# Attention values in one tile of nine columns a head instead of padded copies, TensorE's steps unrolled, expert tiles one step later

## The diff under test

The values of all heads and tokens are kept in one tile, `v_aug` of 16 token tiles by 16 heads of nine columns (eight values and a 1) and 23 columns of zeros at the end. ScalarE writes the projected values there, GpSimd adds the bias in place once (eight token tiles before the scatters, eight after them), and `attend` reads 32 columns from a head's first on, so that the columns behind its nine are those of the heads that follow. Rows 9 to 31 of each group of output rows then hold numbers that nothing reads. `place_v` and `next_values` are gone. TensorE's steps 16 to 47 are written out; the loops of the other engines stay. `MOE_FIRST` is 14 instead of 13.

```diff
@@ -65,6 +65,8 @@
 EXT = 4 * P
 NEAR = 3 * P
 VROW = 32
+VW = DK + 1
+VCOLS = HEADS * VW + VROW - VW
 QSCALE = float(1.0 / DK ** 0.5)
 LN_EPS = 1e-5
 
@@ -79,7 +81,7 @@
 GV = 2 * DFF
 BIASES = GV + D
 ETILES = (TOK * TOPK + EXPERTS * (P - 1)) // P
-MOE_FIRST = 13
+MOE_FIRST = 14
 LOOP = (2, 6)
 
 
@@ -188,8 +190,8 @@
         twos = sb("twos", [P, P], BF16)
         k_aug = sb("k_aug", [P, HG, SEQ], BF16)
         q_aug = sb("q_aug", [P, HG, SEQ], BF16)
-        v_all = sb("v_all", [P, TILES, D])
-        v_aug = sb("v_aug", [P, BLOCKS, HG, VROW])
+        v_aug = sb("v_aug", [P, TILES, VCOLS])
+        v_heads = v_aug[:, :, 0:HEADS * VW].rearrange("p t (h d) -> p t h d", d=VW)
         probs = sb("probs", [P, 2 * HG, 2 * CHUNK])
         o_tok = sb("o_tok", [P, CHUNK // 32, 32])
         o_rcp = sb("o_rcp", [P, CHUNK // 32])
@@ -572,7 +574,7 @@
             pool.memset(v_aug[:], 0.0).then_inc(pool_chain, 1)
             chain[0] += 2
             pool.wait_ge(pool_chain, chain[0])
-            pool.memset(v_aug[:, :, :, DK:DK + 1], 1.0).then_inc(pool_chain, 1)
+            pool.memset(v_heads[:, :, :, DK:DK + 1], 1.0).then_inc(pool_chain, 1)
             chain[0] += 1
 
             def split_rest(n):
@@ -603,24 +605,17 @@
                     pool.tensor_tensor(okc[:, 7:8], okc[:, 6:7], okc[:, 6:7], ALU.mult)
                     pool.partition_all_reduce(all_max, run_max, P, bass.bass_isa.ReduceOp.max).then_inc(gen_total, 1)
 
-            def place_v(it, jp):
-
-                b, hg = it // NHG, it % NHG
-                src = v_all[:, ds(b * BLOCKS + 2 * jp, 2), ds(hg * HG * DK, HG * DK)].rearrange("p j (h d) -> p j h d", d=DK)
-                bias = bv_sb[:, ds(hg * HG * DK, HG * DK)].rearrange("p (h d) -> p h d", d=DK)
-                for j2 in range(2):
-                    pool.tensor_tensor(v_aug[:, 2 * jp + j2, :, 0:DK], src[:, j2], bias, ALU.add).then_inc(v_placed, 1)
-
-            def next_values(it, jp):
-
-
-                pool.wait_ge(pv_done, it * GROUPS + PAIRS + jp + 1)
-                place_v(it + 1, jp)
+            def add_value_bias(n):
+
+                dst = v_heads[:, CT * n:CT * (n + 1), :, 0:DK]
+                bias = bv_sb[:].rearrange("p (h d) -> p h d", d=DK)
+                pool.wait_ge(v_saved, n + 1)
+                for t in range(CT):
+                    pool.tensor_tensor(dst[:, t], dst[:, t], bias, ALU.add).then_inc(v_placed, 1)
 
             pool.wait_ge(ld_bv, 16)
-            pool.wait_ge(v_saved, HALVES)
-            for jp in range(PAIRS):
-                place_v(0, jp)
+            for n in range(HALVES):
+                add_value_bias(n)
 
             pool.memset(b3_sb[:].rearrange("p e f -> p (e f)").bitcast(F32), 0.0).then_inc(b3_clear, 1)
             pool.wait_ge(b3_ready, 3)
@@ -635,7 +630,8 @@
                     for k in range(TOPK):
                         pool.indirect_dma_start(out=xslot_dram, out_offset=bass.IndirectOffsetOnAxis(ap=slot[:, k, t:t + 1], axis=0),
                                                 in_=xn[:, t, :], in_offset=None).then_inc(scattered, 16)
-                next_values(0, jp)
+            for n in range(HALVES, NCH):
+                add_value_bias(n)
 
             pool.wait_ge(ld_bo, 16)
             for n in range(NCH):
@@ -658,15 +654,9 @@
 
             def step(it, g):
                 m = tile_of(it, g)
-                if g == 0:
-                    next_values(it - 1, PAIRS - 1)
-                if g > PAIRS:
-                    next_values(it, g - PAIRS - 1)
                 if going(m, 0):
                     hidden(m, g)
 
-
-            pool.wait_ge(v_saved, NCH)
             for s in range(GROUPS + 1, LOOP[0] * GROUPS):
                 step(s // GROUPS, s % GROUPS)
             with pool.Fori(*LOOP) as it:
@@ -678,7 +668,6 @@
             for r in range(RING):
                 pool.wait_ge(y_stored[r], 16 * (1 + len(range(r, ETILES, RING))))
             for n in range(NCH):
-                next_values(ITERS - 2, n)
                 for t in range(CT * n, CT * (n + 1)):
                     for k in range(TOPK):
                         pool.indirect_dma_start(out=y_tok[:, k, t, :], out_offset=None, in_=yslot_dram,
@@ -739,7 +728,7 @@
             def save_v(n, bank):
 
                 act.wait_ge(v_ready, n + 1)
-                act.activation(v_all[:, CT * n:CT * (n + 1), :], ps[:, bank, :].rearrange("p (t d) -> p t d", d=D),
+                act.activation(v_heads[:, CT * n:CT * (n + 1), :, 0:DK], ps[:, bank, :].rearrange("p (t h d) -> p t h d", h=HEADS, d=DK),
                                ACT.Copy).then_inc(v_saved, 1)
 
             for n in range(HALVES):
@@ -1298,14 +1287,16 @@
                 c, jp = g // PAIRS, g % PAIRS
                 if j2 == 0:
                     pe.wait_ge(probs_ready, it * BANKS + (g + 1) * 2 * HG)
-                    if c == 0:
-                        pe.wait_ge(v_placed, (it * PAIRS + jp + 1) * 2)
-                    if jp == 0 and not (isinstance(it, int) and it == 0):
+                    if g == 0 and it % NHG == 0:
+                        pe.wait_ge(v_placed, (it // NHG + 1) * BLOCKS)
+                    if jp == 0 and it > 0:
 
                         pe.wait_ge(pv_saved, (it - 1) * HALVES + c + 1)
                 j = 2 * jp + j2
+                b, hg = it // NHG, it % NHG
                 for h in range(HG):
-                    last = mm(ps[32 * h:32 * h + VROW, PV_BANKS[c], :], v_aug[:, j, h, :],
+                    at = (hg * HG + h) * VW
+                    last = mm(ps[32 * h:32 * h + VROW, PV_BANKS[c], :], v_aug[:, b * BLOCKS + j, at:at + VROW],
                               probs[:, (g % 2) * HG + h, j2 * CHUNK:(j2 + 1) * CHUNK],
                               start=(j == 0), stop=(j == BLOCKS - 1), tile_position=(0, 32 * h))
                 if j2 == 1:
@@ -1422,11 +1413,8 @@
 
                     pe.wait_ge(slots_ready, 1)
                     project_v(HALVES + g - V_GROUP, V_BANKS[g - V_GROUP])
-            for g in range(GROUPS):
-                step(1, g)
-            with pe.Fori(*LOOP) as it:
-                for g in range(GROUPS):
-                    step(it, g)
+            for s in range(GROUPS, LOOP[1] * GROUPS):
+                step(s // GROUPS, s % GROUPS)
             pe.wait_ge(ld_wo, 16)
             for s in range(LOOP[1] * GROUPS, ITERS * GROUPS):
                 it, g = s // GROUPS, s % GROUPS
```

## The program it belongs to

```python
def layer(x):                       # x: (2, 1024, 128) f32
    xn = layernorm(x)
    return x + attention(xn) + experts(xn)

def attention(x):                   # 16 heads of 8
    q, k, v = split(x @ W_qkv + b_qkv)
    scores = einsum('bihd,bjhd->bhij', q, k) / sqrt(8)
    scores = scores + rel_bias[clip(i - j + 128, 0, 256)]
    attn = softmax(scores)          # over j, 1024 keys
    return einsum('bhij,bjhd->bihd', attn, v).reshape(B, S, D) @ W_out + b_out

def experts(x):                     # 8 experts, the best 2 of each token, D_FF 256
    topv, topi = top_k(x @ Wg.T, 2)
    w = softmax(topv)
    return sum over k of w[k] * ((silu(x @ W1[e] + b1[e]) * (x @ W2[e] + b2[e])) @ W3[e] + b3[e]),  e = topi[k]
```

## The kernel as it stood

| what | value |
| --- | --- |
| time, median of 3 runs | 388.28 us (387.66 to 388.86) |
| span of the profiled execution | 387.1 us |
| instructions | 8962 |
| PE busy | 356.9 us (92%), 2308 instructions |
| ACT busy | 301.9 us (78%) |
| DVE busy | 250.6 us (65%) |
| POOL busy | 190.5 us (49%) |

### One profiled run, no edit

One profiled execution on the slowest core, in us unless ns is written; L12 is line 12 of the kernel. 1 busy time (PEld: TensorE's weight loads), 2 busy tenths in 40 slices (PEclk: granted clock), 3 DMA queues, 4 the chain that ended last, 5 costly groups with the idle time before them and its releaser, 6 DMA issues.

```text
span 387.1 us, 8962 instructions
## 1 busy us (share of the span) xinstructions
PE 356.9 (92%) x2308; PEld 158.7 (41%) x2346; DVE 250.6 (65%) x699; ACT 301.9 (78%) x524; POOL 190.5 (49%) x291
## 2 busy tenths in 40 slices
PE   5788999998499999999999999999999999998796
PEld 5456423222034545454444545444444543421133
DVE  7997765781058833886268833886268834786386
ACT  1556788897278888888788888888888888899481
POOL 8436206777834344544454344543454342777720
PEclk9989999999799999999999999999999999999899
DMA  6665997251233424424244434424243202233201
GB/s 161 130 196 156 290 331 242 79 178 54 64 99 107 116 75 92 141 72 124 65 121 108 111 80 109 118 72 129 64 120 108 76 16 65 77 98 102 54 22 54
DMA packets 47480, 43.34 MB, mean 112 GB/s; under 512 B 5861, under 2 KB 41253, under 8 KB 47309
## 3 DMA queue, kind: packets, MB, share of 16 engines
q1 hardware_dynamic: 44493, 38.16, 35.2%
q0 software_dynamic: 2048, 4.20, 3.6%
q10 hardware_dynamic: 912, 0.66, 0.8%
HBM read 31.09 MB, written 12.10 MB: 112 GB/s over the span
## 4 chain that ended last, share of the span: by engine, by line
PE 66%; POOL 15%; DVE 9%; issue 6%; ACT 3%; POOLq 0%; ACTq 0%; DVEq 0%
PE ps L1308 25%; PE ps L1397 23%; PE ps L1340 9%; POOL xslot_dram L636 8%; POOL xn_cols L684 6%; PE ps L1354 4%; ACT probs L778 3%; DVE xn L846 2%; PE ps L1329 1%; DVE probs L903 1%; POOL v_aug L612 1%; PE ps L1212 1%; DVE st L824 1%; DVE ps L957 1%; PE ps L1206 1%
## 5 line engine op out<-in xcount | busy, mean ns | idle before, releaser
L778 ACT ACTIVATE probs<-ps 128x512 f32<-128x512 f32 x384 | 204.9, 604 | 33.4 <-DVE ps L957 24.9
L1397 PE MATMUL ps<-q_aug,k_aug 128*128 128x512 bf16 x475 | 145.8, 386 | 7.1 <-ACT probs L778 2.4
L1308 PE MATMUL ps<-probs,v_aug 128*32 128x512 f32 x1024 | 138.6, 614 | 11.2 <-POOL v_aug L612 10.5
L957 DVE SCALAR_TENSOR_TENSOR ps<-ps,ndelta,toep 128x256 f32<-128x256 f32 (+2 forms) x160 | 74.6, 513 | 46.7 <-PE ps L1397 45.7
L1397 PEld LDWEIGHTS ps<-q_aug,k_aug 128*128 128x128 bf16 x512 | 40.9, 98 | 132.7 <-ACT probs L778 90.8
L782 ACT ACTIVATE probs<-ps 128x1024 f32<-128x1024 f32 x64 | 64.2, 1023 | 25.0 <-PE ps L1397 24.2
L957 DVE SCALAR_TENSOR_TENSOR ps<-ps,toep 128x384 f32<-128x384 f32 (+2 forms) x160 | 65.5, 451 | 26.7 <-PE ps L1397 26.1
L650 POOL TENSOR_TENSOR room<-room,gv_sb 128x256 f32<-128x256 f32 x39 | 28.7, 736 | 58.2 <-ACT room L786 57.7
L612 POOL TENSOR_TENSOR v_aug<-v_all,bv_sb 128x32 f32<-128x32 f32 (+1 forms) x64 | 15.1, 260 | 63.4 <-PE ps L1308 61.3
L1308 PEld LDWEIGHTS ps<-probs,v_aug 128*32 128x32 f32 x1024 | 20.5, 108 | 61.3 <-issue 57.7
L636 POOL DMA_INDIRECT xslot_dram<-xn,slot x32 | 31.3, 977 | 27.9 <-DVE slot L1017 18.8
(11 more groups left out here) (139 smaller groups left out, 240.4 us busy)
## 6 DMA issues: line engine op xcount, KB each, us to landing
w_ring<-in_w_t SPq DMA_DIRECT2D x39, 256.0 KB, 2.8
q_aug<-parts_dram SPq DMA_DIRECT2D x144, 32.0 KB
k_aug<-parts_dram SPq DMA_DIRECT2D x48, 96.0 KB
toep<-ext_dram SPq DMA_DIRECT2D x4, 768.0 KB, 7.9
parts_dram<-room SPq DMA_DIRECT2D x8, 384.0 KB, 3.1
yslot_dram<-ytok SPq DMA_DIRECT2D x43, 64.0 KB, 1.7
xslot_dram<-hid SPq DMA_DIRECT2D x1, 2496.0 KB, 11.1
room<-xslot_dram SPq DMA_DIRECT2D x39, 64.0 KB, 2.1
```

Source lines behind the costliest of these rows:

```text
L778: act.activation(p[:, j2 * CHUNK:(j2 + 1) * CHUNK], ps[:, 2 * (h % 2) + j2, :], ACT.Exp, scale=QSCALE).then_inc(probs_ready, 1)
L957: last = dve.scalar_tensor_tensor(s, s, less, table, ALU.add, ALU.add)
L1308: last = mm(ps[32 * h:32 * h + VROW, PV_BANKS[c], :], v_aug[:, j, h, :], probs[:, (g % 2) * HG + h, j2 * CHUNK:(j2 + 1) * CHUNK], start=(j ...
L1397: mm(ps[:, 2 * (h % 2) + j2, :], k_aug[:, h, j * P:(j + 1) * P], q_aug[:, h, c * CHUNK:(c + 1) * CHUNK], start=True, stop=True).then_inc(s ...
```

## On the chip

Change in run time: +1.4%.

The changed kernel took 393.52 us (median of 4 runs, 392.87 to 394.07) against 387.97 us (387.13 to 388.86) for the kernel before on the same chip: ratio 1.0145, 95% interval 1.0123 to 1.0168. It is slower by 1.5%, where 381.5 us was forecast. The span of its profiled execution is 390.9 us; in every run of every kernel here whose span is known the time of an execution stands 1.9 to 2.1 us above its span.

The account below looks back on a forecast made before the run. Prediction: waits end in GpSimd's queue and, between its stalls, on TensorE, which bounds the steps; VectorE sets the pace after the third lot. 388.3 - 7.4 + 0.6 = 381.5 us, between 378.0 and 385.5.

Parts of the forecast that it names:

- The wait of TensorE for copies goes, and the first tile is turned at step 14 near 105.3 us: At step 12 TensorE's 5.43 us wait behind GpSimd's 32 scatters goes; step 14 comes 8.7 us earlier than 114.0.
- From there on every step keeps its length: Steps bound by TensorE, in the loop and unrolled alike, stay at 5.44 us.
- The tokens come about 1 us earlier than now: Token loads, at 103.16 us before, bring the tokens about 1 us earlier, in time for the turn near 105.3 us.
- The gathers start near 324.4 us, the third lot is there near 356, and VectorE then sets the pace: At the end, last tile's output near 321 us, third lot near 356 instead of 361.51; TensorE then waits for VectorE.
- The sum: 388.3 less 7.4 plus 0.6: After the third lot VectorE goes on at 358.4 us, 7.4 us earlier; a slow stretch costs 0.6 us: 381.5 us.
- The slow stretch: TensorE, waiting for VectorE from near 353 us, pays a slow stretch again, put at 0.6 us.
- Unrolling is worth nothing: Writing out TensorE's loop gains nothing, as steps bound by TensorE take 5.44 us in loop and unrolled form alike.
- Slower only if the weight loads from slices take longer, 393.8 us: 1,024 weight loads of 108 ns from slices at 36-byte steps take 12 ns more each, none hidden: 393.8 us; slower 0.05.

## Looking back

### Why the prediction was wrong

**The main cause.** GpSimd holds VectorE up. In the changed kernel GpSimd adds the output bias to `x_sb`, the tile of the final sum, in four additions of together 4.91 us, while VectorE wants to run its normalising product (the attention output times the reciprocal of its sums). That product, 0.29 us otherwise, then takes 6.03 us, ScalarE and TensorE stand still behind it, and step 14, from the turn of its expert tile to the next turn, lasts 11.08 us instead of 5.43 before. With only these four additions moved to steps 48 to 51 the kernel took 387.64 us instead of 393.52, and was level with the kernel before (ratio 1.0005, 0.997 to 1.004). With the additions left in place and the expert tiles begun one step earlier, so that TensorE waits 3.89 us for the tokens and the product comes only behind the additions, the product took 0.29 us and the kernel 387.08 us.

The additions are as old as the kernel. Before, they ran from 102.30 to 107.24 us, while VectorE had nothing to do for 13.24 us, in part because TensorE waited 5.43 us for a copy. The change did two things to them. It took that wait away, so that the product comes at 104.64 us instead of 113.34. And it put 3.20 us of other additions, those of the value bias, right ahead of them, so that they start at 105.61 instead of 102.30 and GpSimd is busy without a gap from 102.45 to 110.52. Started at 102.45, the four would have ended near 107.4, and the product would have waited some 2.7 us instead of nearly 6 (an estimate from these times; no run had it).

The Trainium skill ("SBUF — State Buffer", section "Who interferes with whom") says that a VectorE instruction with two inputs in SBUF contends with a GpSimd instruction that reads SBUF, and that who issues first blocks the other fully. The trace agrees on who is hit: the product has both inputs in SBUF and took 6.03 us; VectorE's additions of the bias to scores in PSUM took 0.36 us during the same run of GpSimd. It does not agree that the wait lasts for one instruction: GpSimd's additions take about 1.2 us each, and the product waited through all four. With the additions spread, it did get in between two of the shorter ones (0.72 us). And before, a product that began at 156.80 us took 0.29 us although two copies of GpSimd ran from 156.64 to 157.20. What decides this stays open.

Point by point:

- *The wait of TensorE for copies goes, and the first tile is turned at step 14 near 105.3 us.* Right: the waits of 10.5 us are gone and the turn is at 105.72. The forecast had set against it a turn of step 14 before at 114.0; the trace before has it at 113.53, so that this gain was put 0.5 us too high.
- *From there on every step keeps its length.* This is the step that failed. Step 14 took 11.08 us where 5.44 was forecast, 5.6 us more, as above, and four later steps took 5.83 us instead of 5.44, 1.6 us together. These four come with the copies that were taken out: they had kept GpSimd's hidden-value operation (the first of three on an expert tile, 0.72 us) until after VectorE's product had begun; without them it starts up to 0.02 us ahead of it, and the product takes 0.85 us. With the copies put back, into a tile that nobody reads, and the tiles behind the value tile at their old addresses, the four steps were 5.44 us again. Short additions with fixed addresses in the same place did nothing, as they ended too early. The product stood in the trace of before with a mean of 298 ns, and the forecast never asked what GpSimd does at that moment.
- *The tokens come about 1 us earlier than now.* They came later: their loads began at 103.70 us instead of 103.16. At the turn of the first tile TensorE's weight load waited 0.62 us for them. The memset of the value tile, of which the forecast said nothing, grew from 1,024 to 2,672 columns, 0.99 to 2.37 us on GpSimd, while VectorE normalises the tokens, on which everything waits. The first scatter moved from 60.09 to 61.74 us. With the additions spread, it stood at 63.65 us with the whole memset and at 58.87 us with one of 368 columns, and the time fell from 387.64 to 383.33 us (ratios to the kernel before 1.0005 and 0.989, with intervals that do not meet). That the memset's size costs this there is shown; how it acts on the casts ahead of it is not, and no run shortened it with the additions left where they were.
- *The gathers start near 324.4 us, the third lot is there near 356, and VectorE then sets the pace.* The gathers are GpSimd's indirect loads of the experts' results, and VectorE adds them in four lots. The chain was right and its start was late: 333.41 and 365.00. About 1 us of this has nothing to do with GpSimd: the forecast let 3.4 us pass from the last tile's output to the first gather, and the changed kernel took 4.43 (328.98 to 333.41).
- *The sum: 388.3 less 7.4 plus 0.6.* VectorE was to be through with the third lot and go on 7.4 us earlier than at 365.80; it did so at 367.33, 1.5 us later. The slow stretch behind it, put at 0.6 us, measured 2.3: from there to the end of the span it took 23.6 us instead of 21.3, with a granted clock of 0.68 and 0.63 from 366 to 376 us, where before it was 0.67 from 361 to 366 and 1.00 from then on. The two make the 3.8 us by which the span grew.
- *Unrolling is worth nothing.* Right: alone in the kernel before it gave 387.44 us, ratio 0.9983 (0.996 to 1.0006).
- *Slower only if the weight loads from slices take longer, 393.8 us.* This was the one way to a slower kernel that was named, and it did not happen: 108 ns before and after. That the measured 393.52 us stands next to its figure is chance. The real way was left out, and the 5% for slower left it no room.

With the additions spread and the memset short, the gathers started at 324.31 us, the third lot was added from 355.94, and the time was 383.33 us, inside the range of 378.0 to 385.5. That looks like the forecast and is in part luck: the first tile was turned at 102.82 us, 2.5 us ahead of the forecast, and this was used up by the four long steps (1.6 us) and by the 1 us too little ahead of the gathers. No kernel was run with the four steps short as well.

### What to carry to other kernels

Before taking a wait away, look at what the other engines do in the idle time that it makes, VectorE and GpSimd above all: work that hid in the gap can meet live work afterwards. Here it paid to give GpSimd's elementwise additions single places with gaps between instead of one unbroken run, and to clear only what nobody else writes. The least work is not always the fastest order: with 40 more small operations on GpSimd (copy traffic put back, and tiles at their old addresses) four steps were shorter, as one operation came 0.4 us later.

### What the runs showed of the hardware that was not expected

A VectorE product of 128x128 with both inputs in SBUF waited through several GpSimd operations in a row, 6.03 us instead of 0.29, and not just for the one under way. A few hundredths of a microsecond between the starts of two instructions went with a product of 0.29 or of 0.85 us: 0.85 to 0.87 with GpSimd's start together with it or at most 0.02 us ahead, 0.29 to 0.32 with its start 0.04 us or more behind. Where it was 0.04 to 0.06 us behind, GpSimd's operation took 0.82 to 0.84 us instead of 0.72. And a GpSimd memset 1.4 us longer (2.37 against 0.99 us) went with casts ahead of it of 5.07 to 5.82 us instead of 2.90 to 3.07, and with a first scatter at 61.74 to 63.73 us instead of 59.82 and 60.09.
